# Graph attention: queries kept in fp32 instead of three bf16 parts, and the node stage ahead of it unrolled and double buffered

**Profile.** One profiled execution on the slowest core, in us unless ns is written; L12 is line 12 of the kernel. 1 busy time (PEld: TensorE's weight loads), 2 busy tenths in 40 slices (PEclk: granted clock), 3 DMA queues, 4 the chain that ended last, 5 costly groups with the idle time before them and its releaser, 6 DMA issues. The chain is left out here.

```text
span 6619.7 us, 103954 instructions
## 1 busy us (share of the span) xinstructions
PE 3804.1 (57%) x22797; PEld 3077.4 (46%) x22798; DVE 3791.3 (57%) x8547; ACT 1440.2 (22%) x3669; POOL 3705.7 (56%) x3791
## 2 busy tenths in 40 slices
PE   5847777777779533333344444444236746765676
PEld 4635555556557333333333222222125546665666
DVE  7856666666669633444454444444388874444443
ACT  5724444444410200000011000000013331111111
POOL 0046666666631077777715777777414417777773
PEclk9958888888889755555565555555569875556556
DMA  3057777777744112222217888888934422222221
GB/s 100 2 153 232 230 233 231 230 231 233 231 103 102 46 53 52 52 53 52 52 36 231 266 267 268 270 273 266 183 87 137 132 83 59 58 58 58 58 58 42
DMA packets 906173, 920.69 MB, mean 139 GB/s; under 512 B 329848, under 2 KB 744650, under 8 KB 905994
## 3 DMA queue, kind: packets, MB, share of 16 engines
q1 hardware_dynamic: 754906, 542.66, 29.5%
q0 software_dynamic: 138544, 371.96, 17.9%
q10 hardware_dynamic: 12672, 5.51, 0.4%
HBM read 678.28 MB, written 241.47 MB: 139 GB/s over the span
## 5 line engine op out<-in xcount | busy, mean ns | idle before, releaser
L1502 POOL DMA_INDIRECT edges_kv<-kv,edges_idx x896 | 937.6, 1046 | 462.2 <-issue 268.7
L953 POOL DMA_INDIRECT by_src<-edges_rows,edges_pos x832 | 866.1, 1041 | 538.6 <-issue 292.3
L2068 POOL DMA_INDIRECT sum_rows<-table,sum_idx x832 | 806.4, 969 | 354.2 <-issue 253.2
L1258 POOL DMA_INDIRECT sum_rows<-table,sum_idx x832 | 787.8, 947 | 377.8 <-issue 252.0
L1335 PE MATMUL sum_p_sum<-sum_hot,sum_rows 128*128 128x128 f32 x1664 | 387.9, 427 | 662.7 <-DMA sum_rows<-table,sum_idx 662.7
L726 PE MATMUL edges_p_attr<-k_wekv,edges_attr 128*128 128x256 f32 x1664 | 573.8, 505 | 266.1 <-ACT edges_rows L801 266.0
L1335 PEld LDWEIGHTS sum_p_sum<-sum_hot,sum_rows 128*128 128x128 f32 x1664 | 360.1, 328 | 690.6 <-issue 690.6
L1581 DVE TENSOR_TENSOR edges_kv<-edges_kv,edges_ekv 128x1024 f32<-128x1024 f32 x224 | 265.1, 1224 | 628.9 <-DMA edges_kv<-kv,edges_idx 628.9
L2167 PE MATMUL sum_p_sum<-sum_hot,sum_msg 128*128 128x128 f32 x1664 | 387.9, 427 | 349.2 <-DVE a_acc L2127 343.3
L726 PEld LDWEIGHTS edges_p_attr<-k_wekv,edges_attr 128*128 128x128 f32 x1664 | 404.2, 255 | 342.8 <-ACT edges_rows L801 272.6
L1314 DVE TENSOR_TENSOR a_acc<-a_acc,sum_p_sum 128x128 f32 x832 | 234.1, 281 | 545.8 <-PE sum_p_sum L1335 545.0
(11 more groups left out here) (376 smaller groups left out, 7773.6 us busy)
## 6 DMA issues: line engine op xcount, KB each, us to landing
edges_ekv<-by_src SPq DMA_DIRECT2D x112, 1024.0 KB
v<-edges_kv SPq DMA_DIRECT2D x112, 512.0 KB, 4.0
sum_vv<-v SPq DMA_DIRECT2D x112, 512.0 KB, 3.9
edges_attr<-in_attr128T SPq DMA_DIRECT2D x104, 512.0 KB
edges_near<-h_in SPq DMA_DIRECT2D x832, 48.0 KB
sum_rows<-by_src SPq DMA_DIRECT2D x112, 264.0 KB, 3.0
edges_src_b<-rel SPq DMA_DIRECT2D x112, 256.0 KB
edges_dst_b<-dst SPq DMA_DIRECT2D x104, 256.0 KB
```

Source lines behind the costliest of these rows:

```text
L953: nc.gpsimd.indirect_dma_start(Dr.by_src0, bass.IndirectOffsetOnAxis(pos[:, q, j:j + 1], 0), rows[:, q % 2, j, :], None).then_inc(scattere ...
L1258: nc.gpsimd.indirect_dma_start(rows[:, q, j, :], None, Dr.table, bass.IndirectOffsetOnAxis(idx[:, q, j:j + 1], 0)).then_inc(fetched[q], 16)
L1502: nc.gpsimd.indirect_dma_start(kv[:, q, j, :], None, Dr.kv, bass.IndirectOffsetOnAxis(idx[:, q, j:j + 1], 0)).then_inc(fetched[q], 16)
L2068: nc.gpsimd.indirect_dma_start(rows[:, q, j, :], None, Dr.table, bass.IndirectOffsetOnAxis(idx[:, q, j:j + 1], 0)).then_inc(fetched[q], 16)
```

**Starting point.**

| what | value |
| --- | --- |
| median of 3 runs | 6623.15 us (6616.01 to 6624.39) |
| time of the profiled execution | 6620.97 us |
| its span | 6619.7 us |
| busy share of the span: PE, DVE, ACT, POOL | 57%, 57%, 22%, 56% |
| node stage: first normalization to last query product's copy | inside 3406 to 3518 us |
| edge stage: first to last indirect fetch (L1502) | 3517.5 to 4752.1 us |
| granted TensorE clock, 3400 to 3520 us in slices of 20 us | 0.50, 0.68, 0.83, 0.67, 0.82, 0.70 |
| granted TensorE clock, 3540 to 3640 us | 0.50 |
| DMA share in 3540 to 3640 us | 0.88, 278 GB/s |

**Reference program.**

```python
def _L2_gnn_ref(x, edges, Wq, Wk, Wv, Wek, Wev, W_exp, W_out, edge_index):
    n = x.shape[0]
    scale = HD ** (-0.5)
    src, dst = (edge_index[0], edge_index[1])
    q = (x @ Wq).reshape(n, H, HD)[src]
    k = (x @ Wk).reshape(n, H, HD)[dst]
    v_nodes = (x @ Wv).reshape(n, EH, HD)
    v = v_nodes[dst]
    ek = (edges @ Wek).reshape(-1, H, HD)
    ev = (edges @ Wev).reshape(-1, EH, HD)
    attn = jnp.einsum('ehd,ehd->eh', q, (k + ek) * scale)
    attn = attn @ W_exp
    ... # softmax over the edges of each src, weighted sum of (v + ev), @ W_out
h = jnp.maximum(_layernorm(x, axis=-1), 0.0)
x = x + _L2_gnn_ref(h, edge_attr_128, L2_gnn_Wq, ..., edge_index)
```

**Modification.** Queries are kept as one fp32 row per node instead of three bf16 parts, the one-hots are fp32, and one fp32 product per tile picks them. In the node stage the loops are written out, the normalized and the turned blocks and the PSUM tile of the turn have two buffers each, TensorE turns step i + 1 ahead of the products of step i, the query products of a part all come ahead of its key and value products, and the PSUM tile of keys and values has one buffer instead of two. VectorE copies the queries once instead of splitting them. Shapes of the edge stage's other work are as before.

```diff
@@ -1377,67 +1377,87 @@
 
 def nodes_before_attention(nc, K, Dr, s):
 
-    hs, hT, rest = s.sb("h", [P, R, D]), s.sb("hT", [P, R, D]), s.sb("rest", [P, 4, D])
+    hs, hT = s.sb("h", [P, 2, R, D]), s.sb("hT", [P, 2, R * D])
     kv = s.sb("kv", [P, 2, 4, 2 * D])
-    p_t, p_q, p_kv = s.ps("p_t", [P, 1024]), s.ps("p_q", [P, 2, 4, D]), s.ps("p_kv", [P, 2, 2, 2, 2 * D])
+    p_t = [s.ps(f"p_t{h}", [P, 1024]) for h in range(2)]
+    p_q = [s.ps(f"p_q{c}", [P, 4, D]) for c in range(2)]
+    p_kv = s.ps("p_kv", [P, 2, 2, 2 * D])
     h_ready, turned, copied, made, q_kept, kv_kept, tick = (s.sem(n) for n in ("h", "t", "copied", "made", "q", "kv", "tick"))
     stored = [s.sem("stored0"), s.sem("stored1")]
     parts = [(0, 4), (4, 3)]
     with nc.Block() as block:
         @block.scalar
         def _(act):
-            for c in range(2):
-                act.sem_inc(stored[c], 16)
-            act.sem_inc(kv_kept, 2)
-            with nc.scalar.Fori(0, NI) as i:
-                act.wait_ge(copied, i + 1)
-                normed(nc, K, act, i, hs, tick).then_inc(h_ready, 1)
+            def norm(i):
+
+                if i > 1:
+                    act.wait_ge(turned, i - 1)
+                normed(nc, K, act, i, hs[:, i % 2], tick).then_inc(h_ready, 1)
+
+            norm(0)
+            for i in range(NI):
+                if i < NI - 1:
+                    norm(i + 1)
                 for c, (r, n) in enumerate(parts):
-                    act.wait_ge(made, 2 * i + c + 3)
-                    act.wait_ge(stored[c], i * 16 + 16)
-                    nc.scalar.copy(kv[:, c, 0:n, :].rearrange("p n f -> p (n f)"), p_kv[:, c].rearrange("p b n f -> p (b n f)")[:, 0:n * 2 * D]).then_inc(kv_kept, 1)
+                    act.wait_ge(made, 2 * i + c + 1)
+                    if i:
+                        act.wait_ge(stored[c], i * 16)
+                    nc.scalar.copy(kv[:, c, 0:n, :].rearrange("p n f -> p (n f)"), p_kv[:].rearrange("p b n f -> p (b n f)")[:, 0:n * 2 * D]).then_inc(kv_kept, 1)
 
         @block.tensor
         def _(pe):
-            pe.sem_inc(made, 2)
-            with nc.tensor.Fori(0, NI) as i:
+            def turn(i):
+
                 pe.wait_ge(h_ready, i + 1)
+                if i > 1:
+                    pe.wait_ge(copied, i - 1)
                 for r in range(R):
-                    tr = nc.tensor.transpose(p_t[:, r * P:(r + 1) * P], hs[:, r, :], K.ident[:])
+                    tr = nc.tensor.transpose(p_t[i % 2][:, r * P:(r + 1) * P], hs[:, i % 2, r, :], K.ident[:])
                 tr.then_inc(turned, 1)
-                pe.wait_ge(copied, i + 2)
+
+            turn(0)
+            for i in range(NI):
+                if i < NI - 1:
+                    turn(i + 1)
+                pe.wait_ge(copied, i + 1)
                 for c, (r, n) in enumerate(parts):
-                    pe.wait_ge(q_kept, (2 * i + c) * 5 + 5)
-                    pe.wait_ge(kv_kept, 2 * i + c + 1)
+                    if i:
+                        pe.wait_ge(q_kept, 2 * i + c - 1)
                     for m in range(n):
-                        nc.tensor.matmul(p_q[:, c, m, :], hT[:, r + m, :], K.wqkv[:, 0:D], start=True, stop=True)
-                        mm = nc.tensor.matmul(p_kv[:, c, m // 2, m % 2, :], hT[:, r + m, :], K.wqkv[:, D:], start=True, stop=True)
+                        nc.tensor.matmul(p_q[c][:, m, :], hT[:, i % 2, (r + m) * D:(r + m + 1) * D], K.wqkv[:, 0:D], start=True, stop=True)
+                    if 2 * i + c:
+                        pe.wait_ge(kv_kept, 2 * i + c)
+                    for m in range(n):
+                        mm = nc.tensor.matmul(p_kv[:, m // 2, m % 2, :], hT[:, i % 2, (r + m) * D:(r + m + 1) * D], K.wqkv[:, D:], start=True, stop=True)
                     mm.then_inc(made, 1)
 
         @block.vector
         def _(dve):
-            dve.sem_inc(copied, 1)
-            dve.sem_inc(q_kept, 10)
-            nc.vector.memset(K.q[:, NB:NB + 1, :, :], 0.0)
-            with nc.vector.Fori(0, NI) as i:
+            def copy(i):
+
                 dve.wait_ge(turned, i + 1)
-                dve.wait_ge(made, 2 * i + 2)
-                nc.vector.tensor_copy(hT[:].rearrange("p r d -> p (r d)"), p_t[:, 0:R * D]).then_inc(copied, 1)
+                if i > 1:
+                    dve.wait_ge(made, 2 * i - 2)
+                nc.vector.tensor_copy(hT[:, i % 2], p_t[i % 2][:, 0:R * D]).then_inc(copied, 1)
+
+            nc.vector.memset(K.q[:, NB:NB + 1, :], 0.0)
+            copy(0)
+            for i in range(NI):
                 for c, (r, n) in enumerate(parts):
-                    dve.wait_ge(made, 2 * i + c + 3)
-                    dve.sem_inc(tick, 1)
-                    split3(nc, dve, p_q[:, c, 0:n, :], [K.q[:, bass.ds(i * R + r, n), k, :] for k in range(3)], rest[:, 0:n, :], q_kept, (2 * i + c) * 5 + 10, tick)
+                    dve.wait_ge(made, 2 * i + c + 1)
+                    nc.vector.tensor_copy(K.q[:, i * R + r:i * R + r + n, :], p_q[c][:, 0:n, :]).then_inc(q_kept, 1)
+                    if c == 0 and i < NI - 1:
+                        copy(i + 1)
 
         @block.sync
         def _(sp):
             table = Dr.kv.rearrange("(b p) f -> p b f", p=P)
-            with nc.sync.Fori(0, NI) as i:
+            for i in range(NI):
                 for c, (r, n) in enumerate(parts):
-                    sp.wait_ge(kv_kept, 2 * i + c + 3)
-                    sp.sem_inc(tick, 1)
-                    nc.sync.dma_start(table[:, bass.ds(i * R + r, n), :], kv[:, c, 0:n, :]).then_inc(stored[c], 16)
+                    sp.wait_ge(kv_kept, 2 * i + c + 1)
+                    nc.sync.dma_start(table[:, i * R + r:i * R + r + n, :], kv[:, c, 0:n, :]).then_inc(stored[c], 16)
             for c in range(2):
-                sp.wait_ge(stored[c], 16 * NI + 16)
+                sp.wait_ge(stored[c], 16 * NI)
 
 
 def attention_edges(nc, K, Dr, s):
@@ -1448,7 +1468,7 @@
     idx = s.sb("idx", [P, L, G], I32)
     kv, ekv = s.sb("kv", [P, L, G, 2 * D]), s.sb("ekv", [P, L, G, 2 * D])
     src_b = s.sb("src_b", [P, L, GE], BF16)
-    shot = s.sb("src_hotT", [P, 2, GE], BF16)
+    shot = s.sb("src_hotT", [P, 2, GE])
     prod = s.sb("prod", [P, 2, G, D])
     score = s.sb("score", [P, 2, G * H])
     scoreT, logit = s.sb("scoreT", [G * H, 2, P]), s.sb("logit", [G * H, 2, P])
@@ -1608,9 +1628,7 @@
                     pe.wait_ge(prod_ready, 2 * g + c + 1)
                     pe.sem_inc(tick, 1)
                     for j in range(C * c, C * c + C):
-                        for k in range(3):
-                            mm = nc.tensor.matmul(p_q[:, h, c, j % C, :], shot[:, h, j * P:(j + 1) * P], K.q[:, bass.ds(blk[j], 1), k, :].rearrange("p a d -> p (a d)"),
-                                                  start=(k == 0), stop=(k == 2))
+                        mm = nc.tensor.matmul(p_q[:, h, c, j % C, :], shot[:, h, j * P:(j + 1) * P], K.q[:, bass.ds(blk[j], 1), :].rearrange("p a d -> p (a d)"), start=True, stop=True)
                     mm.then_inc(q_ready, 1)
 
             def scores(g, h):
@@ -2352,7 +2370,7 @@
             with Space(nc, "norm2") as s:
                 layer_norm_stats(nc, K, s)
             with Space(nc, "q") as q:
-                K.q = q.sb("q", [P, NB + 1, 3, D], BF16)
+                K.q = q.sb("q", [P, NB + 1, D])
                 with Space(nc, "nodes2") as s:
                     nodes_before_attention(nc, K, Dr, s)
                 with Space(nc, "edges2") as s:
```

**Estimate beforehand.** GpSimd's fetches bound the edge stage, which stays within 5 us; the node stage gains 12 to 14 us, perhaps 2 to 6 more, less 1 to 3. The sum is 16 us less: 6607 us, range 6588 to 6623 us.

**Outcome.** About level: a run takes 0.4% more time than it did.

The changed kernel took 6644.99 us (median of 8 runs, 6640.4 to 6649.62) against 6616.41 us for the kernel before (8 runs, 6613.57 to 6624.39). The ratio is 1.004, with a 95% interval of 1.0029 to 1.0051: 28.6 us slower, where 16 us faster was predicted. (The prediction started from 6623.15 us, the median of three of those eight runs.) The profiled execution of the changed kernel has a span of 6641.3 us.

The account below looks back on a forecast made before the run.

Parts of the forecast that it names:

- The edge stage is bound by the fetches: Edge stage, some 1235 us: GpSimd's fetches set its length, 777.3 us busy plus 222.4 us issue gaps in 1000 us.
- GpSimd never waits for TensorE or VectorE: Edge stage: GpSimd's busy time and its own issue gaps fill the 1000 us window, leaving no waits for those engines.
- within 5 us: Edge stage: its time, some 1235 us, should change by no more than 5 us.
- The size of the one-hot: Edge stage, VectorE: 477 ns per group in bf16, estimated at 0.5 to 1.1 us in fp32.
- the rival: Edge stage: longer fp32 one-hots hold up GpSimd's fetch by 0.3 us per group, 34 us, giving 6641 us; no separate chance.
- slower by over 0.2%: Whole kernel: the outcome of a slowdown beyond 0.2%, given a chance of 0.08.
- The picking product is off the path: Edge stage, TensorE: eight fp32 products take 3.1 us against 3.4 us in bf16 per group, with 5.1 us idle.
- the size foretold: Node stage: 12 to 14 us less over six or seven steps, perhaps 2 to 6 more, less 1 to 3.
- a wait for the copy of the turned blocks: Node stage: TensorE's 2.05 us idle per 13.8 us step goes, 12 to 14 us over six or seven steps.
- the wait of 3.58 us for the normalization: Node stage: this TensorE idle stays, since ScalarE normalizes only after the previous step's last key and value copy.
- the clock and the last split: Node stage: higher TensorE clock and a last split of some 3 us no longer ending it may give 2 to 6 us.
- the single buffer: Node stage: one buffer of keys and values instead of two may take 1 to 3 us back.

**Why the prediction was wrong.**

**The main cause.** The edge stage is paced by GpSimd, which fetches keys and values with 896 indirect DMA instructions, one behind the other with 0.30 us between them to issue the next. A fetch that starts while VectorE runs the one-hot (the comparison that marks each edge's source) waits until that instruction ends, and every fetch behind it starts later. The change wrote the one-hot in fp32 instead of bf16; the instruction grew from 477 ns to 744 ns, the fetch that meets it from 1.16 us to 1.44 us, and the stage from 1234.6 us to 1263.7 us. The delay of the fetches that started during a one-hot went from 19.7 us to 48.7 us over the stage, 29.0 us more, which is the stage's growth. Four further kernels show it. With the fp32 one-hots kept and the bf16 products put back the stage stayed at 1263.9 us and the time at 6644.5 us. With bf16 one-hots, widened by ScalarE, and the fp32 product kept, the stage took 1225.8 us and the kernel 6608.5 us. With the fp32 one-hot cut into two instructions the stage took 1228.5 us and the kernel 6608.2 us. With the fp32 one-hot issued twice the stage took 1262.2 us: a fetch waits for the one instruction in flight, not for VectorE's time. In the second and third, 26 to 27 us of the 35 to 38 us by which the stage is shorter are the one-hots'; the rest are delays by the adds of keys and values, which differ from kernel to kernel for a reason that no run shows.

The Trainium skill, "SBUF — State Buffer", section "SBUF: two separate sides", has VectorE and GpSimd share one pair of SBUF ports under an exclusive lock, taken by a VectorE instruction in a two-port mode, or by one with two SBUF inputs against a GpSimd instruction that reads SBUF, and says that a DMA issued from GpSimd cannot have its descriptors written while a two-port instruction runs. The trace agrees for the one-hot (SBUF to SBUF) and for the reductions and the products that read PSUM, which held none of the 91 fetches that started beside one of them alone in a window of 1000 us before. For an instruction with two tensor inputs the same section reports, under "Who interferes with whom", that it did not stall a DMA; here the adds, with both inputs in SBUF, held fetches by 71.0 us over the stage, and the measurement decides. The same skill, "VectorE: DVE Perf Modes", section "The perf-mode tier table (the rule you actually need)", puts such an operation at four elements a cycle in bf16 and two in fp32 from SBUF. The table has no row for bf16 in and fp32 out. Estimated from its rates and the page's 0.96 GHz, 1024 elements take 267 ns and 533 ns, a difference of 267 ns; the trace's 477 ns and 744 ns differ by 267 ns too, which fits two a cycle for the mixed form.

**"The edge stage is bound by the fetches" was right.** In each of the eight kernels that were traced the stage lasted 295 to 298 us more than the fetches were busy.

**"GpSimd never waits for TensorE or VectorE" was the step that failed.** It was read from busy time: 777.3 us busy and 222.4 us of issue gaps fill the 1000 us, with no VectorE among the releasers. But the wait for VectorE lies inside the instruction and is counted as busy. The trace of the kernel before had the sign: a mean of 1053 ns over a median of 946 ns, and in the timeline a fetch of 1.16 us beside the one-hot among fetches of 0.95 us. From the busy time the prediction concluded that a longer one-hot costs nothing since VectorE waits for the fetches anyway, and put the change of the stage "within 5 us"; it was 29.1 us.

**The size of the one-hot was right, and so was the rival.** It was estimated at 0.5 to 1.1 us and took 744 ns. The sentence for the other side said that a longer one-hot could hold up a fetch by 0.3 us per group, 34 us in all, for 6641 us; measured were 0.27 us per group over a window of 1000 us, 29 us over the stage, and 6645 us. That the total came so close is in part luck: 12 us of it are from later stages that the sentence did not speak of, and its start, 6623 us, was 7 us above the median of eight runs. All of slower by over 0.2% was given a chance of 0.08, though the 1.16 us in the trace spoke for it. The failure is one of weight: a mechanism with a trace behind it was treated as a leftover.

**"The picking product is off the path" was right.** This is the one-hot product on TensorE that picks each edge's query. TensorE kept 5.1 us per group to spare, and going from one fp32 product to three bf16 ones moved nothing.

**The node stage came out at the size foretold, in part by another way.** The prediction took 2.05 us off each of six or seven steps of 13.8 us, for a wait for the copy of the turned blocks, let the wait of 3.58 us for the normalization stand, added some for the clock and the last split and took some off for the single buffer; the middles of its terms add up to 15 us, and it put 16 us. The edge stage began 18.3 us earlier. The 2.05 us went and the 3.58 us stayed, as foretold, but the steady steps took 11.4 and 12.5 us in turn, only 1.7 us less each, 8.7 us over five of them. Another 8.1 us came from the last step (5.6 us instead of 13.7 us), which has neither a normalization nor a turn in its way any more; no term had it. That the sum fits is thus luck in part. With the new node stage alone the kernel took 6610.5 us against 6619.6 us.

**What no step foresaw** is the stage of the weighted sums, whose code is the same. It took 463.0 us before and 471.6 us after, at a granted clock of 0.91 and 0.81, each a mean over stretches at its two levels, 1.2 and 2.4 GHz. Over the eight profiled kernels its time goes with that clock: 461.4 us at 0.89, 463.0 us at 0.91, 463.8 us at 0.88, 468.0 and 468.4 us at 0.85, 471.6 us at 0.81, 473.5 us and 474.7 us at 0.80. Some 9 us of the 21.6 us between the two traces are from there, and another 3.3 us from the last layer's message sums, whose cause stays open as well. No run changed the clock by itself, so that it sets the time of this stage is argued and not shown. Why the granted clock differs between kernels that are alike in that stage stays open: the kernel with the one-hot issued twice has an edge stage as long as the changed kernel's (1262.2 us), started its last fetch within 2 us of the same time, and yet got 0.89 and ran 13.6 us faster as a whole.

**What to carry to other kernels.**

Where GpSimd's indirect DMAs set the pace, compare the mean of one with its median before calling VectorE off the path: held time is shown as busy. VectorE instructions of the kinds that held fetches here (a comparison from SBUF to SBUF, an add of two SBUF tensors) should then be short, or lie where no fetch starts. Cutting the comparison in two made the changed kernel 37 us faster, and leaving the widening to ScalarE 36 us; of both, 26 to 27 us are traced to the one-hots. A change of type from bf16 to fp32 on the path of one engine can cost on another engine, even where it makes the engine it was meant for no slower.

**What the runs showed that was not expected.**

- A held fetch waits for one VectorE instruction only, the one that runs when the fetch starts. It ends 0.82 us after that instruction does, whatever comes next (0.81 to 0.83 us for each of the 86 and 99 fetches that a one-hot held before and after): 1.44 us behind a one-hot of 0.74 us, also with a second one right behind the first, and 1.17 us behind a half of 0.48 us.
- The hold depends on where the fetch starts: with the one-hot 0.12 us ahead of it the fetch took 1.44 us, with the one-hot 0.25 us ahead 1.32 us. Once an add has held a fetch, the rest of VectorE's work on the group and the fetches at 1.25 us each run in step: the one-hot starts some 0.12 us ahead of a fetch in 82 of 90 groups. A second reduction of 1.13 us in between made these 0.12 us into 0.25 us, which fits.
- A stage with the same code ran at granted clocks of 0.80 to 0.91 from kernel to kernel and took 461 to 475 us with it.
